# Attention and hop stage: the hop's bias added by VectorE on the way out of PSUM, in place of a TensorE product and a ScalarE copy

## What was changed

The bias is loaded broadcast over all 128 partitions in float32 and no longer split into two parts. The hop's first product opens the bank itself. `hop_out` moves from ScalarE to VectorE, where it is one `tensor_tensor` that reads the bank and the bias and writes `s1`. VectorE runs it for bank 0 after the second `e_max` of the turn, and for bank 1 after the third. The product of ones with `bias2`, the ScalarE copy and the preparation of `bias2` are gone.

```diff
-        bias2 = sb("bias2", [P, N], F32R)
...
-        biasb = sb("biasb", [LO_ROW + 1, N])
-        bias_hi = sb("bias_hi", [LO_ROW + 1, N], F32R)
+        biasb = sb("biasb", [P, N])
...
-            sp.dma_start(biasb[:], bias.partition_broadcast(LO_ROW + 1)).then_inc(const_loaded, 16)
+            sp.dma_start(biasb[:], bias.partition_broadcast(P)).then_inc(const_loaded, 16)
...
-            def hop_out(m, par, c):
-                act.wait_ge(hop_full, NC * m + c + 1)
-                nc.scalar.activation(s1[par][:, c], ring[:, c], ACT.Copy).then_inc(s1_ready, 1)
...
                 outputs(n)
-                if before:
-                    hop_out(n - 1, 1 - par, 0)
                 if coming:
                     e_high(n + 1, 1 - par, 0)
                     e_high(n + 1, 1 - par, 1)
-                if before:
-                    hop_out(n - 1, 1 - par, 1)
...
-            nc.vector.memset(bias2[:].bitcast(F32), 0.0).then_inc(bias_ready, 1)
...
-            nc.vector.tensor_copy(bias2[0:1], biasb[0:1]).then_inc(bias_ready, 1)
-            step(nc.vector.tensor_copy(bias_hi[:], biasb[:]))
-            nc.vector.tensor_tensor(bias2[LO_ROW:LO_ROW + 1], biasb[LO_ROW:LO_ROW + 1],
-                                    bias_hi[LO_ROW:LO_ROW + 1].bitcast(F32), ALU.subtract).then_inc(bias_ready, 1)
...
+            def hop_out(m, par, c, reused=True):
+
+                dve.wait_ge(hop_full, NC * m + c + 1)
+                if c == 0 and reused:
+                    dve.wait_ge(y_ready, NC * (m - 1))
+                nc.vector.tensor_tensor(s1[par][:, c], ring[:, c], biasb[:], ALU.add).then_inc(s1_ready, 1)
...
                 denominators(n)
-                if coming:
-                    for c in range(NN):
+                for c in range(NN):
+                    if coming:
                         e_max(n + 1, c)
+                    if before and c in (1, 2):
+                        hop_out(n - 1, 1 - par, c - 1, earliest)
...
-                    nc.tensor.matmul(ring[:, i], ones_r[:], bias2[:], start=True, stop=False)
...
-                                                   start=False, stop=(k == NC - 1 and (l, r) == PASSES[-1]))
+                                                   start=(k == 0 and (l, r) == PASSES[0]), stop=(k == NC - 1 and (l, r) == PASSES[-1]))
```

More of the change, by code:

```diff
@@ L109, in attention_and_hop @@
     YPAGES = -(-YW // PAGE) * PAGE
-    LO_ROW = 32
     ident, ones, ones_r = setup["ident"], setup["ones"], setup["ones_r"]
@@ L179, in attention_and_hop @@
         ones_ready = sem("ones_ready")
-        bias_ready = sem("bias_ready")
         x_loaded = sem("x_loaded")
@@ L433, in _ @@
             second_norm(BATCH - 2, 0)
-            for c in range(NC):
-                hop_out(BATCH - 1, 1, c)
             second_norm(BATCH - 1, 1)
@@ L465, in _ @@
             dve.wait_ge(hop_ready, 1)
-            dve.wait_ge(bias_ready, 1)
-            nc.vector.tensor_copy(bias2[0:1], biasb[0:1]).then_inc(bias_ready, 1)
-            step(nc.vector.tensor_copy(bias_hi[:], biasb[:]))
-            nc.vector.tensor_tensor(bias2[LO_ROW:LO_ROW + 1], biasb[LO_ROW:LO_ROW + 1],
-                                    bias_hi[LO_ROW:LO_ROW + 1].bitcast(F32), ALU.subtract).then_inc(bias_ready, 1)
             dve.wait_ge(zeros_ready, 1)
@@ L601, in _ @@
             for c in range(NC):
+                hop_out(BATCH - 1, 1, c)
                 hop_row_stats(BATCH - 1, 1, c)
@@ L704, in _ @@
             pe.wait_ge(hop_ready, 1)
-            pe.wait_ge(bias_ready, 3)
             pe.wait_ge(ones_ready, 4)
```

## The program it belongs to

```python
# layer 0, attention (wm is adj)
scores = leaky_relu(q[:, None, :] + k[:, :, None], 0.01)      # q = wq.x, k = wk.x
out = einsum('oc,bcm->bom', adj, einsum('bcn,bmn->bcm', x, softmax(scores, -1))) + bm
x = layernorm(x + relu(out))
# layer 1, hop
W = adj * adj
x = layernorm(x + einsum('bnf,nm->bmf', x, W) + bias)         # bias has 512 elements, one a feature
# layers 2 and 3: similarity kernels and projections with 512x512 weights
x = layernorm(x + layer2(x)); x = layernorm(x + layer3(x))
```

## The kernel as it stood

| | |
|---|---|
| time, median of 3 | 2027.93 us (2027.58 to 2028.88) |
| profiled execution | 2025.83 us, span 2024.0 us |
| PE busy | 1976.0 us (98% of the span) |
| DVE busy | 1361.4 us (67%) |
| ACT busy | 930.8 us (46%) |
| POOL busy | 469.6 us (23%), nearly all in the first quarter |
| granted TensorE clock | 0.997 of full speed |

### Profiler output for the unedited kernel

The page is one execution under the profiler, slowest core; times in us unless marked ns, Lnnn a source line. Parts: engine busy times, 40 slices in busy tenths (PEclk is TensorE's granted clock), DMA queues, the critical chain, the costliest instruction groups (busy, mean ns, idle before and its releaser), DMA issues.

```text
span 2024.0 us, 33916 instructions
## 1 busy us (share of the span) xinstructions
PE 1976.0 (98%) x10560; PEld 1671.2 (83%) x10560; DVE 1361.4 (67%) x4168; ACT 930.8 (46%) x1898; POOL 469.6 (23%) x493
## 2 busy tenths in 40 slices
PE   6999999999999999999999999999999999999998
PEld 5888888886888888888888888788888888888886
DVE  6888888886566666666666665566666656666665
ACT  4777777775333343333333433333334334333333
POOL 4877878783000000000000000000000000000000
PEclk9999999999999999999999999999999999999999
DMA  2223333352311212112111121211121221121111
GB/s 85 105 101 117 104 114 104 114 189 87 104 63 62 73 68 81 68 62 83 62 62 62 64 71 54 104 63 63 62 73 62 74 82 62 63 82 63 62 42 63
DMA packets 82900, 161.04 MB, mean 80 GB/s; under 512 B 4203, under 2 KB 4971, under 8 KB 82828
## 3 DMA queue, kind: packets, MB, share of 16 engines
q1 hardware_dynamic: 82828, 160.26, 22.7%
HBM read 109.91 MB, written 50.33 MB: 79 GB/s over the span
## 4 chain that ended last, share of the span: by engine, by line
issue 70%; POOL 5%; POOLq 0%; ACT 0%; ACTq 0%
POOL l_rstd L945 2%; POOL l_rn L941 2%; POOL l_nmr L947 0%; POOLq L937 0%; POOLq L944 0%; POOLq L946 0%; POOLq L940 0%; ACT l_s L1008 0%; ACTq L775 0%; POOL l_expo L934 0%; POOL l_unread L936 0%; POOLq L113 0%
## 5 line engine op out<-in xcount | busy, mean ns | idle before, releaser
L1308 PE MATMUL wide<-l_uT,l_xT 128*128 128x512 f32 x1536 | 380.1, 397 | 0.0
L1248 PE MATMUL l_ring<-l_wvo,l_xT 128*128 128x512 f32 x1536 | 371.2, 394 | 0.0
L1248 PEld LDWEIGHTS l_ring<-l_wvo,l_xT 128*128 128x128 f32 x1536 | 283.8, 188 | 56.4
L1308 PEld LDWEIGHTS wide<-l_uT,l_xT 128*128 128x128 f32 x1536 | 281.6, 188 | 55.7 <-issue 0.5
L1048 DVE TENSOR_TENSOR l_uT<-l_ring,l_uT 128x512 fp32r<-128x512 f32 x256 | 177.0, 691 | 206.7 <-ACT l_uT L954 206.0
L954 ACT ACTIVATE l_uT<-l_ring 128x512 fp32r<-128x512 f32 x256 | 152.5, 596 | 329.7 <-PE l_ring L1248 329.7
L1248 PE MATMUL l_ring<-l_xT,l_wl 128*128 128x512 f32 x960 | 238.9, 390 | 0.0
L1248 PE MATMUL l_ring<-l_xT,l_wg 128*128 128x512 f32 x960 | 222.8, 389 | 0.0
L945 POOL TENSOR_TENSOR l_rstd<-l_ve,l_expo 128x2 f32<-128x2 f32 x64 | 44.1, 690 | 757.3 <-DVE l_nmean L1196 757.3
L1248 PEld LDWEIGHTS l_ring<-l_xT,l_wl 128*128 128x128 f32 x960 | 180.3, 188 | 38.3
L1248 PEld LDWEIGHTS l_ring<-l_xT,l_wg 128*128 128x128 f32 x960 | 180.2, 188 | 37.4
(11 more groups left out here) (139 smaller groups left out, 3016.4 us busy)
## 6 DMA issues: line engine op xcount, KB each, us to landing
l_x_tr<-out_x SPq DMA_DIRECT2D x32, 1024.0 KB, 5.4
l_x_res<-out_x SPq DMA_DIRECT2D x32, 1024.0 KB, 5.4
out_x<-l_s SPq DMA_DIRECT2D x64, 512.0 KB, 2.8
a_x_in<-in_x SPq DMA_DIRECT2D x32, 512.0 KB, 3.3
a_x_res<-in_x SPq DMA_DIRECT2D x32, 512.0 KB, 3.3
out_x<-a_yout SPq DMA_DIRECT2D x32, 512.0 KB, 2.8
l_stage_a<-in_wl SPq DMA_DIRECT2D x2, 1024.0 KB, 7.8
l_stage_b<-in_wg SPq DMA_DIRECT2D x2, 1024.0 KB, 10.9
```

The source lines that it names most:

```text
L1248: ins = nc.tensor.matmul(ring[:, bank], lhs(l, k), rhs(r, k), start=(n == 0), stop=(n == 3 * len(ks) - 1))
L1308: ins = nc.tensor.matmul(gram[:, i], xT2[par][:, l, k, i * P:(i + 1) * P], uT2[:, r, k, :, b * C:(b + 1) * C], start=(n == 0), stop=(n == ...
```

## Timing with the edit

The edit cost 0.77% of the run time.

The changed kernel takes 2043.55 us (2042.51 to 2044.73, 4 runs) against 2027.76 us (2027.36 to 2028.88, 4 runs) before: a ratio of 1.0077, 95% interval 1.006 to 1.0095, or 15.8 us slower. The profiled execution took 2043.58 us, its span 2041.0 us, 17.0 us more than the span before.

The account below looks back on a forecast made before the run. The prediction took a loop through DVE and POOL to set the first stage's turn: 30 turns of 0.5 us added 15 us, start and tail gave back 1 to 2 us, making 2041 us, range 2028 to 2047.

Parts of the forecast that it names:

- PE's 98% misleads; PE waits for DVE: First stage's steady turn: PE waits 0.38 us before the hop; only the second bias product, at most 0.39 us, delays work.
- `kpos` seems to be held until POOL is done: First stage's turn: DVE's tiny `kpos`, begun at 315.45, ends at 316.71, just as POOL's subtraction does, delaying the hop's scale.
- The residual starts 0.6 us later, less 0.1 for overlap: DVE's residual, each first-stage turn: 1.38 us of additions and 0.3 us of waiting exceed 1.07 us idle; overlap returns perhaps 0.1.
- Nothing absorbs it ahead of the variance: 30 turns of 0.5 us, 15 us: First stage, between DVE's residual and variance: the delay passes on in full, 0.5 us in each of 30 turns, 15 us.
- The start and the tail give back 1 to 2 us: Kernel's start, without preparing `bias2`, and its tail: together an estimated 1 to 2 us saved.
- the turn follows PE and gains 8 us: First stage: delay absorbed before POOL's release, 0.2 to 0.3 us saved per turn, about 8 us, 2020 us; faster had 0.11.

## Review

### Why the prediction was right: the additions went into the loop that sets the turn

**The main cause.** The changed kernel is 15.8 us slower (ratio 1.0077, 1.006 to 1.0095), chiefly because its two additions stand in VectorE's program ahead of work that sets the length of a turn. That work is a loop: VectorE's residual, statistics and variance, GpSimd's `rstd` and subtraction, VectorE's `kpos` (a small operation of the next element's attention, behind which the hop's low part stands in VectorE's program), the hop's scale and low part, the hop, and then the two additions on VectorE, ahead of the next residual. A turn of the first stage takes 14.70 us in place of 14.37 us, 9.9 us over 30 turns, and the variance comes later by the same 0.33 us after the turn's first `e_max`. With the additions left where they are and only the variance moved about 1 us earlier in VectorE's program, a turn took 14.05 us, and the whole kernel 2020.9 us, 22.6 us less than the changed kernel and a little less than the kernel before (ratio 0.9975, 0.9964 to 0.9985). TensorE's wait at the transposes for the bank that VectorE empties grew in that run (0.52 us where the changed kernel has 0.35) while the turn became shorter, so that wait is not what set the turn of 14.70 us. What the same move would bring without the change was not measured, so this run doesn't show that the change itself gains anything.

**"PE's 98% misleads; PE waits for DVE."** Right as far as the bias products go. The wait of TensorE ahead of the hop grew from 0.38 to 0.61 us when the bias products went. With the bias products alone taken away, and the ScalarE copy kept, the kernel took 2025.2 us against 2026.3 us, a ratio of 0.9992 (0.9982 to 1.0002). The Trainium skill, "Perfetto Trace Analysis", section "Identifying the Most-Contended Engine", says that the busy share of matmuls is not a good measure of how close a kernel is to its limit. The trace agrees: PE is shown at 98% of the span in the kernel before, and taking 64 products away changed the time by no more than the runs' noise.

**"`kpos` seems to be held until POOL is done."** Right. This operation on 128x4 elements takes 1.25 us while GpSimd's subtraction runs, and ends within 0.03 us of it in the steady turns, both before and after. With GpSimd idle, in the changed kernel's second turn, it took 0.22 us, and with the variance moved, where the subtraction had only 0.18 us to go, it took 0.22 us as well. VectorE's `tensor_tensor` with one input in PSUM was not held by GpSimd (the low part of y, 0.41 us beside GpSimd's low part of `e`). The Trainium skill, "SBUF — State Buffer", section "Who interferes with whom", says that a VectorE instruction with two inputs in SBUF contends with a GpSimd instruction that reads SBUF. The trace agrees: `kpos` has two such inputs; the addition from PSUM has one, and took 0.69 us beside GpSimd's work.

**"The residual starts 0.6 us later, less 0.1 for overlap."** Right: after the first `e_max` of the turn it starts at 4.47 us and not at 4.00, 0.47 us later.

**"Nothing absorbs it ahead of the variance: 30 turns of 0.5 us, 15 us."** This term was mis-sized. By the variance 0.33 us of the 0.47 us are left, and that is what a turn grew by: 9.9 us. The two residuals, which before waited for bank 1 between them (1.50 us), now run back to back (1.40 us); a wait of 0.08 us at the third of the four low parts of y went as well.

**"The start and the tail give back 1 to 2 us."** The end of the first stage gave back 0.8 us. The start did not: the first reciprocal came 2.5 us later. That is not the change's doing as far as the runs show. Of two kernels with the same program up to there, the changed one and the one with the variance moved, one had its first reciprocal at 33.93 us and the other at 31.38 us, and the kernel before and the one without the bias products at 31.45 and 33.67 us. The granted TensorE clock from 16 to 34 us was 0.72 in the two late ones and 0.81 in the two early ones: the early matmuls ran at the lower of the two levels (1.2 GHz) for longer, in the changed kernel all the time from 20 to 28 us (granted 0.50), in the kernel before only for part of it (0.76). The clock of that stretch is not the whole of it, though: the kernel before with twelve memsets at the end of its first stage, which opens with the same program, had 0.91 there and its mark at 32.21 us.

**What the sum had left out.** The second stage, whose code is the same, took 5.4 us more. VectorE stood idle some 4.2 us at the return of both loops there, 12 times in place of 5, with nothing to wait for that the profile shows, and the DMA queue that loads instructions moved 78 packets in place of 49. Twelve memsets added to the kernel before, in an idle stretch at the end of the first stage, where they make VectorE's program as long as the changed kernel's, brought the same 12 idle stretches (79 packets) and made the first of the two layers 2.0 us longer (2.8 in the changed kernel). That part is shown to hang on what stands ahead of the loops in VectorE's program. The changed kernel's other 2.6 us, in the second layer, did not come with the memsets, although the idle stretches did. TensorE's wait for GpSimd's `l_rn` (a small operation in the second stage) is 3.3 us in that layer of the changed kernel, 0.5 before and 0.2 with the memsets. TensorE's shorter program is not the cause: with the bias products alone taken away the layer took what it took before, to 0.04 us. The cause stays open. So the total of 2043.6 us came near the forecast of 2041 us partly by luck: a loop term taken 5 us too large was offset by 5 us in the second stage that were not foreseen, and the start, forecast as a gain, came 2.5 us later.

**The other side, "the turn follows PE and gains 8 us".** With the bias products alone taken away a turn gained 0.07 us. ScalarE's copy of bank 1 stood behind two other operations in ScalarE's program and started no earlier than they allowed (308.90 us, where they end at 309.00), so a bank that was full earlier had nobody to take it.

### What to carry to other kernels

Before work is moved to an engine with idle time, find which of its later instructions releases another engine, and ask how late that one becomes: 1.07 us of idle time ahead of the residual did not hold 1.38 us of additions plus a wait for the bank. If the work must move, see what can step ahead of it: in the changed kernel, the variance moved ahead of two low parts took 19 us off 30 turns. When a stage that a change does not touch gets slower, look also for idle time put down to issue at the returns of its loops, and then for whether it reaches the engine that sets the time: two kernels with the same 6 stretches, about 25 us, took 811.9 and 815.0 us for the same layer.

### What the runs showed of the hardware that was not expected

- VectorE's idle time at the return of a loop can hang on what stands ahead of the loop in its program: 12 memsets more turned 0 such stretches in the first loop into 6, about 4.1 us each, and the 49 packets of the queue that loads instructions into 79. The layer as a whole lost only 0.34 us for each (2.0 us in 6).
- The granted TensorE clock early in the execution differs between executions whose programs open alike, and so does the first turn's mark. The changed kernel has the mark at 33.93 us with a clock of 0.72, and with its variance moved at 31.38 with 0.81; the kernel before has it at 31.45 with 0.81, and with the twelve memsets at 32.21 with 0.91. So the mark doesn't follow this clock alone. With the memsets the first 24 products took 5.53 us, as in the changed kernel, where the kernel before took 4.66. The view by windows, for 16 to 34 us (us, busy times of PE, PEld, DVE, ACT, POOL, granted clock, DMA share, GB/s) of the changed kernel, then of the one with the variance earlier, then of the kernel before with twelve memsets:

```profile
16.00:34.00 18.00, 13.96 (x81) 13.48 (x82) 8.55 (x23) 6.53 (x17) 9.74 (x6) 0.72 0.27 88
```

```profile
16.00:34.00 18.00, 13.21 (x89) 12.54 (x89) 10.58 (x24) 8.06 (x22) 10.00 (x7) 0.81 0.25 88
```

```profile
16.00:34.00 18.00, 11.87 (x82) 11.23 (x82) 10.26 (x25) 8.02 (x21) 9.73 (x6) 0.91 0.26 88
```
